# Longer buffer rings in the weight transform, a fourth score buffer in attention, and one semaphore per engine

**Profile.** How to read it: one execution, slowest core, us unless ns; L and a number is a source line. 1 busy time by engine, 2 the same in 40 slices (tenths; PEclk the granted TensorE clock), 3 DMA queues, 4 the chain that set the end, 5 groups by cost and what they waited for, 6 DMA issues and landing times.

```text
span 11874.0 us, 96888 instructions; the slowest of 8 cores (11805.6 to 11874.0 us)
## 1 busy us (share of the span) xinstructions
PE 8513.3 (72%) x34560; PEld 3437.8 (29%) x34560; DVE 2949.0 (25%) x4099; ACT 2170.2 (18%) x2967; POOL 1757.4 (15%) x3364
## 2 busy tenths in 40 slices
PE   3450007766673866667997978969979889699897
PEld 0110003211131411123433434424334334243342
DVE  4550022355533255533001111010011010100101
ACT  0000010355522055533001001010010010100100
POOL 0116732100001300000020020110200201101102
PEclk9999999755586955568998999989989999899998
DMA  8549973200043400024434343344343443433433
GB/s 179 138 123 99 97 100 47 42 8 7 0 142 75 65 11 7 0 68 156 150 126 156 137 146 149 132 145 151 128 154 137 139 151 135 146 149 127 152 146 126
DMA packets 497544, 1291.03 MB, mean 109 GB/s; under 512 B 132402, under 2 KB 304434, under 8 KB 406962
## 3 DMA queue, kind: packets, MB, share of 16 engines
q0 software_dynamic: 410112, 981.68, 32.1%
q1 hardware_dynamic: 86962, 303.15, 7.7%
HBM read 1276.18 MB, written 218.10 MB: 126 GB/s over the span
## 4 chain that ended last, share of the span: by engine, by line
PE 41%; DMA 7%; DVE 3%; issue 2%; ACT 2%; POOL 0%; DVEq 0%; ACTq 0%; POOLq 0%; SPq 0%
PE PSA L780 15%; PE PSA L786 14%; DMA B3B<-w2pt 6%; PE PSA L821 5%; PE PSB L821 5%; DMA B3F<-xmid 1%; DVE B3F L201 1%; PE PSA L652 1%; PE PSB L652 1%; DVE BIG L836 1%; DVE B3F L862 1%; ACT B3F L207 1%; ACT B3F L204 1%; ACT B3F L856 0%; DMA BIG<-wot 0%
## 5 line engine op out<-in xcount | busy, mean ns | idle before, releaser
L780 PE MATMUL PSA<-BIG 128*128 128x512 bf16 x8192 | 3126.5, 382 | 509.8 <-DVE BIG L795 472.0
L786 PE MATMUL PSA<-BIG 128*128 128x512 bf16 x8192 | 3125.4, 382 | 0.0
L821 PE MATMUL PSA<-B3B,BIG 128*128 128x512 bf16 x4096 | 1084.0, 388 | 220.2 <-DMA B3B<-w2pt 150.2
L780 PEld LDWEIGHTS PSA<-BIG 128*128 128x128 bf16 x8192 | 805.9, 98 | 1494.2 <-issue 540.1
L795 DVE TENSOR_TENSOR BIG<-B3F,PSA 128x512 bf16<-128x512 f32 x512 | 352.3, 688 | 3139.9 <-ACT B3F L792 3096.4
L786 PEld LDWEIGHTS PSA<-BIG 128*128 128x128 bf16 x8192 | 805.5, 98 | 978.4 <-issue 23.2
L821 PE MATMUL PSB<-B3B,BIG 128*128 128x512 bf16 x4096 | 1078.2, 387 | 0.0
L549 PE MATMUL PSB<-B3B,BIG 128*65 128x512 bf16 x1408 | 647.1, 628 | 497.2 <-DVE B3F L580 497.2
L792 ACT ACTIVATE B3F<-PSA 128x512 f32<-128x512 f32 x512 | 305.7, 597 | 3156.3 <-PE PSA L780 3089.0
L519 DVE SCALAR_TENSOR_TENSOR B3F<-rb,PSA 128x1024 f32<-128x1024 bf16 (+1 forms) x768 | 830.6, 1128 | 146.5 <-PE PSA L508 143.0
L344 PE MATMUL PSB<-idb,B3B 128*128 128x128 bf16 x512 | 59.7, 309 | 1065.7 <-issue 721.6
(11 more groups left out here) (86 smaller groups left out, 6084.7 us busy)
## 6 DMA issues: line engine op xcount, KB each, us to landing
BIG<-w1tb POOLq DMA_DIRECT2D x256, 1024.0 KB, 5.5
BIG<-w3tb POOLq DMA_DIRECT2D x256, 1024.0 KB, 7.7
B3B<-w2pt POOLq DMA_DIRECT2D x1024, 256.0 KB, 3.1
B3F<-xin SPq DMA_DIRECT2D x64, 1024.0 KB, 6.7
B3F<-xmid SPq DMA_DIRECT2D x64, 1024.0 KB, 6.9
BIG<-w2t POOLq DMA_DIRECT2D x64, 512.0 KB, 7.5
ubuf<-BIG SPq DMA_DIRECT2D x64, 512.0 KB, 3.6
BIG<-ubuf POOLq DMA_DIRECT2D x128, 256.0 KB, 4.4
```

Source lines behind the costliest of these rows:

```text
L780: E.matmul(PA(b2), W1B[s][:, d * 256 + h2 * 128: d * 256 + h2 * 128 + 128], XN2T[:, d * 512:(d + 1) * 512], start=(d == 0), stop=(d == NT ...
L786: E.matmul(PA(b2), W3B[s][:, d * 256 + h2 * 128: d * 256 + h2 * 128 + 128], XN2T[:, d * 512:(d + 1) * 512], start=(d == 0), stop=(d == NT ...
L821: E.matmul(ps[:, b2 * 512:(b2 + 1) * 512], hidT[:, h2 * 512 + n * 128: h2 * 512 + n * 128 + 128], W2PS[s][:, d * 512:(d + 1) * 512], start ...
```

**Starting point.**

| | us |
|---|---|
| five runs | 11889.87, 11902.46, 12413.29, 12520.30, 12683.35 |
| median of the five | 12413.29 |
| the profiled execution's own time | 11875.51 |
| its span, slowest core | 11874.0 |
| p1a, first to last matmul start | 16.6 to 375.8 |
| p1b, first to last matmul start | 385.0 to 928.7 |

**Reference program.**

```python
def fwht(x):                       # Walsh-Hadamard transform of the last axis, 8192 long
    h = 1
    while h < n:
        xb = x.reshape(-1, n // (2 * h), 2, h)
        a = xb[:, :, 0, :]; b = xb[:, :, 1, :]
        x = jnp.stack([a + b, a - b], axis=2).reshape(-1, n)
        h *= 2
    return x * (1 / sqrt(n))

def ffn(x, W1, W2, W3):            # 2048 -> 8192 -> 2048
    hidden = silu(x @ W1.T) * (x @ W3.T)
    return fwht(hidden) @ W2.T

def attn(x, Wq, bq, Wk, bk, Wv, bv, Wo):   # 32 query heads, 8 KV heads of 64
    q, k, v = x @ Wq.T + bq, x @ Wk.T + bk, x @ Wv.T + bv
    sim = (q / 8) @ k.T + slope[g] * -|i - j|
    return softmax(sim) @ v @ Wo.T

x = x + layernorm(attn(layernorm(x), ...))
x = x + layernorm(ffn(layernorm(x), ...))
```

**Modification.** Four things: the engine semaphores are named without the phase, so one semaphore per engine counts through the whole program; p1a has three slots in place of two for loads and for stores; p1b has four in place of two; and attention has four `ESTS` buffers in place of three, for which the row `RCF` moves from column 3072 to 9280 of its tensor.

```diff
-EST0, RCF0, BC0, TMP0 = 0, 3072, 7744, 8768
+EST0, RCF0, BC0, TMP0 = 0, 9280, 7744, 8768
...
         for e in ENGINES:
-            self.eq[e] = self.queue(f"{e}.{tag}")
+            self.eq[e] = self.queue(f"eng.{e}")
...
             p.start_phase("p1a")
-            tst = [BIG[:, i * 2048:(i + 1) * 2048] for i in range(2)]
-            ust = [BIG[:, 4096 + i * 2048: 4096 + (i + 1) * 2048] for i in range(2)]
+            tst = [BIG[:, i * 2048:(i + 1) * 2048] for i in range(3)]
+            ust = [BIG[:, 6144 + i * 2048: 6144 + (i + 1) * 2048] for i in range(3)]
...
-                sl = a % 2
+                sl = a % 3
...
             p.start_phase("p1b")
-            u2st = [BIG2[0:64, i * 2048:(i + 1) * 2048] for i in range(2)]
-            wst = [BIG2[0:64, 4096 + i * 2048: 4096 + (i + 1) * 2048] for i in range(2)]
+            u2st = [BIG2[0:64, i * 2048:(i + 1) * 2048] for i in range(4)]
+            wst = [BIG2[0:64, 8192 + i * 2048: 8192 + (i + 1) * 2048] for i in range(4)]
...
-                sl = b_ % 2
+                sl = b_ % 4
...
-                ESTS = [B3F[:, EST0 + i * 1024: EST0 + (i + 1) * 1024] for i in range(3)]
+                ESTS = [B3F[:, EST0 + i * 1024: EST0 + (i + 1) * 1024] for i in range(4)]
...
-                        esl = kp % 3
+                        esl = kp % 4
...
-                                     deps=[t_qk, stt_war.get(kp - 3)])
+                                     deps=[t_qk, stt_war.get(kp - 4)])
```

**Predicted.** Two stages that nothing overlaps were to gain: the second from a too short ring, the first near its DMA limit. Savings of 193 and 32 us, 225 us in all, gave about 11,670 us, range 11,590 to 11,800 us.

**After the run.** The kernel now needs 2.7% less time.

| | us |
|---|---|
| before, undisturbed runs, shortest and longest | 11878.80, 11902.46 |
| after, undisturbed runs | 11550.25, 11626.26 |
| ratio after / before, 95% interval | 0.9726, 0.9620 to 0.9832 |
| profiled execution after: span of the slowest core | 11548.6 |

The change makes the kernel 2.7% faster; the interval still holds 2%. Five of ten executions before and four of six after took longer, with a lower granted clock on a die in those after, so the medians of all (11976.25 and 11953.64 us) lie close, and the ratio uses only the others, here called undisturbed.

What follows compares the result with a forecast made beforehand.

Steps and rivals of the forecast that it cites:

- The second stage's ring is too short and no engine is full: Second transform stage: load issue waited 439.3 us for VectorE to free a slot, TensorE then 232.0 us for the load.
- 2.75 us a tile in the second stage, a saving of 193 us: Second transform stage with four slots: 352 us against 545 us, held short of VectorE's full pace.
- VectorE's limit: Second transform stage: 0.61 us an eviction, 2.44 us a tile, 312 us for 128 tiles; reached in full, 11,630 us overall.
- The first stage saves 32 us: First transform stage, 369 us and near its DMA limit: saves 32 us if the DMA share rises from 0.84 to 0.92.
- The sum: Whole kernel: 225 us off the two shortest runs before, to about 11,670 us, 1.9% faster.
- The fourth score buffer buys nothing: Attention: no gain, as the VectorE operation writing the buffer waited only 2.6 us for ScalarE, against 143.0 us for TensorE.
- Shared semaphores are worth zero: Phase starts: sharing semaphores drops some waits there, put at zero.
- The strongest way to the other side: Both transform stages: more transfers in flight only lengthen each, pace stays, about 11,900 us; no separate chance given.

**Why the prediction was right, and what it had too small.**

**The main cause.** The second transform stage, p1b (64-row tiles loaded from `ubuf`), ran with two load slots whose round trip was longer than the work on two tiles. With its rings lengthened to four and nothing else changed, it fell to 316.6 us; the stage takes about 550 us without that, and the changed kernel took 320.6 us against 552.9 before, 232 of the 308 us by which the span of the median core fell. The stages follow one another with no overlap, so all of it reaches the end. The round trip is to be read in the timeline of the kernel before (core 4; start us, length, engine, instructions merged, idle time and releaser):

```profile
605.23 0.51 POOL L103 DMA_DIRECT2D BIG<-ubuf  x1 [5.64 <-DVE BIG L287]
607.62 0.51 POOL L103 DMA_DIRECT2D BIG<-ubuf  x1 [1.88 <-DVE BIG L287]
...
609.83 1.46 PE L283 MATMUL PSA<-BIG,h64b 64*64 64x512 bf16 x3 [3.79 <-DMA BIG<-ubuf]
610.61 4.87 DVE L287 TENSOR_SCALAR BIG<-PSA 64x512 bf16<-64x512 f32 x8 [3.52 <-PE PSA L283]
...
611.44 2.99 PE L283 MATMUL PSA<-BIG,h64b 64*64 64x512 bf16 x5 [0.15 <-DVE BIG L287]
...
613.62 0.51 POOL L103 DMA_DIRECT2D BIG<-ubuf  x1 [5.49 <-DVE BIG L287]
```

A load is issued at 605.23 us, its tile's first matmul starts at 609.83, and the slot is loaded again at 613.62: 8.39 us, in which two slots pass two tiles, 4.2 us a tile. The four evictions of a tile need 4.87/2 = 2.44 us. If the round trip stayed the same, four slots would allow 8.39/4 = 2.10 us a tile, an estimate, which is less than VectorE needs. The profile after shows VectorE's pace: 82 tiles in 200 us, 2.43 us a tile, with VectorE busy 196.53 us. That VectorE and not TensorE sets it, the rows above show: the first three matmuls took 1.46 us together, and the next waited for an eviction. The Trainium skill, Trainium Kernel Development and Optimization, Best Practices, says to double-buffer so that transfers overlap compute; here two buffers were not enough, as TensorE's 3.79 us of waiting for a load in these 8.39 us show.

**"The second stage's ring is too short and no engine is full": right.** Putting only the store slots to four changed nothing (545.6 us); putting only the load slots to four gave 388.2 us. What the prediction does not say is that both rings have to grow: with four load and two store slots VectorE waited for the store of two tiles ago and took 2.98 us a tile.

**"2.75 us a tile in the second stage, a saving of 193 us": too small by 39 us.** The prediction named VectorE's limit, 2.44 us a tile, and then held back because the DMA engines would have to go from a share of 0.47 to 0.82. They came close to that: at 2.43 us a tile the share was 0.78, and the first stage shows 1.03. Holding back was the step that failed; the limit reckoned from VectorE's own rows was the number to trust.

**"The first stage saves 32 us": 50 us.** The sum took a DMA share of 0.92 as its ceiling. The share rose from 0.84 to 1.03 and the tiles from 26 to 30 in 150 us. The 50 us are of one profile each; over all runs two slots took 370.3 to 381.7 us and three 324.2 to 331.3 us. It is mostly the DMA that bounds the stage now: a fourth slot gave 319.4 us against 324.2 with three, while each load's landing went from 10.4 to 15.1 us.

**"The fourth score buffer buys nothing": wrong by 9 us for each of the two batch entries.** The prediction priced only the idle time that the profile puts down to ScalarE, 2.6 us. With the buffer attention took 1061.9 us for the first entry; with the buffer, but each score operation still waiting for the exponential three operations back, it took 1071.3 us, against 1070.8 before. So the buffer itself is worth nothing, as predicted, but with it the program leaves out 123 of the 382 waits for ScalarE that VectorE's score operations of an entry carry, 0.08 us each on average, though by the profile ScalarE was what a score operation waited for last in only two cases. The Trainium skill, Advanced Engine Details and Errata, Network/Comms, gives 50 to 100 ns for reading a semaphore from a sequencer; the measured 0.08 us is of that size, and whether it is that read no run here shows.

**"Shared semaphores are worth zero": right.** Alone they left both transform stages and attention where they were (374.8, 547.2 and 1070.5 us).

**The strongest way to the other side, more transfers in flight that only make each longer, did not come in the second stage.** Loads there landed in 5.0 us in place of 4.4, and stores in 3.7 in place of 3.0, and four slots covered that. In the first stage it came in part: loads landed in 10.7 us in place of 7.5, and the stage was still 50 us shorter. The Trainium skill, DMA: Bandwidth & Descriptors, Anatomy of one DMA — SWDGE (gpsimd) path, fits 2.0 us plus the bytes over 436 GB/s to a load of this kind, an estimate of 2.6 us for the 256 KB of a load in the second stage; the measured 4.4 and 5.0 us are well above it.

**The sum.** Predicted were 193 + 32 = 225 us, 1.9%; the stages gave 232 + 50 + 9 + 9 = 300 us (the second entry's attention taken as the 9.4 us by which the rest up to the feed-forward part is shorter), and the ratio of the undisturbed runs is 0.9726, 2.7% faster (interval 1.7 to 3.8%). Direction and mechanism were right, and all three terms were sized too low. Whether the gain is over 2% stays open, since the interval holds 2%. Of the two undisturbed runs after, one (11626.26 us) lies within the stated range of 11,590 to 11,800 us and the other (11550.25 us) below it. That the first lies within is luck: the median span of its eight cores is 11556.7 us and of the other's 11525.6, both below the range, and only its slowest core, at 11624.6 us, is inside.

**What to carry to other kernels.**

Size a ring by the slot's round trip in the timeline, from one issue of a load into it to the next, divided by the time that the busiest engine needs for a tile; here 8.39/2.43 = 3.5, so four (three were not tried in this stage), and then look at the store ring, which is the next to bind. Where the transfers already set the pace, a further slot mainly lengthens each of them. In a loop of about a microsecond per operation count the wait instructions as well as the waiting: one that an earlier wait already covers can be left out, and here cost 0.08 us on average if it was not.

**What the runs showed of the hardware.**

The DMA share of the profile is no fraction with a ceiling of 1: it read 1.03 in the first stage with three slots and with four. Nor does it follow the bytes: it read 1.25 at 97 GB/s while the kernel before copied W1 and W3 (1000 to 1600 us), and 0.78 at 216 GB/s in the second stage after.

TensorE's time for a 64x512 matmul did not follow the granted clock in the second transform stage. In the run with four load and two store slots core 2 was granted 0.50 (1.2 GHz) from 450 to 650 us and core 0 1.00 (2.4 GHz):

```profile
450.00:650.00 200.00, 156.28 (x262) 32.45 (x261) 160.42 (x260) 0.00 (x0) 33.62 (x66) 0.50 0.68 172
```

```profile
450.00:650.00 200.00, 162.90 (x273) 33.76 (x272) 168.16 (x273) 0.00 (x0) 34.66 (x68) 1.00 0.70 179
```

156.28/262 and 162.90/273 are both 0.60 us a matmul. That alone could be VectorE's pace, 160.42/260 and 168.16/273 = 0.62 us an eviction. But three matmuls that found free banks took the same 1.46 us in the kernel before, on core 2 at a granted 0.50 (600 to 800 us) as on core 4 at 1.00:

```profile
604.31 1.46 PE L283 MATMUL PSA<-BIG,h64b 64*64 64x512 bf16 x3 [3.95 <-DMA BIG<-ubuf]
```

```profile
609.83 1.46 PE L283 MATMUL PSA<-BIG,h64b 64*64 64x512 bf16 x3 [3.79 <-DMA BIG<-ubuf]
```

In attention the time does follow it: four score matmuls of 64x512 in a row, on core 4 of the kernel before, took 1.03 us where the granted clock was 0.89 (2650 to 2653 us) and 1.88 us where it was 0.50 (2659 to 2662 us):

```profile
2650.84 1.03 PE L508 MATMUL PSA<-B3B,BIG 64*128 64x512 bf16 x4
...
2659.30 1.88 PE L508 MATMUL PSA<-B3B,BIG 64*128 64x512 bf16 x4
```

So a granted clock of 1.00 in a row does not by itself mean the shorter time; why it did not show in the second transform stage was not tried.
